# Masks as rows of the contraction, a doubled Q/K tile, and copies moved to ScalarE

## The edit

The masks become 64 rows at the head of the contraction: on the query side they hold an identity, on the key side the mask of a block. A key column needs another mask as upper half of one window than as lower half of the next, so the keys are kept twice (even and odd blocks), with the queries between, in one tile `QK` of 114 rows; there are two such tiles, used in turn. The mask matmuls go. In setup VectorE fills the padding and the rows from 96 on, and two DMAs copy the mask rows to all heads; the spreading of parts takes 16 DMAs per element, all on SyncE's queue, where it took 10 there and 2 on ScalarE's. The row maxima leave the gating chain, and the first quantization's scales enter it; the scaling by them and two copies go from VectorE to ScalarE. Some large tiles share memory, and four engines' loops are partly unrolled by two.

```diff
             def row_scores(...)
-                    pe.matmul(bank[:, 0:HG * KT], identb[:, :], mask_s[:, t:t + 1, :].broadcast_to([P, HG, KT]),
-                              start=True, stop=False, skip_group_check=True)
                     for h in range(HG):
                         for j in range(P // QT):
                             q0 = P * t + QT * j
+                            k0 = key_column(q0)
                             tile = pe.matmul(bank[QT * j:QT * j + QT, KT * h:KT * h + KT],
-                                             Q[0:ROWS, HG * hg + h, q0:q0 + QT], K[0:ROWS, HG * hg + h, q0:q0 + KT],
-                                             start=False, stop=(h == HG - 1), skip_group_check=True)
+                                             QK[o][0:PROWS, HG * hg + h, QC + q0:QC + q0 + QT],
+                                             QK[o][0:PROWS, HG * hg + h, k0:k0 + KT],
+                                             start=True, stop=True, skip_group_check=True)
             def key_scores(...)
-                pe.matmul(bank[:, :], identb[:, :], mask_t[:, min(n, 1):min(n, 1) + 1, :].broadcast_to([P, 8, WIN]),
-                          start=True, stop=False, skip_group_check=True)
...
             def fill_masks():   # before front_apply(0) in VectorE's program
-                put("K_empty", K[:, :, 0:WIN], 0.0)
-                put("mask_s", mask_s[:, :, :], 0.0)
-                put("mask_t", mask_t[:, :, :], 0.0)
+                put("mrows", mrows[:, WIN:], 0.0)
+                put("mrows_pad", mrows[:, 0:WIN], MASKED)
+                for qk_ in QK:
+                    put("QK", qk_[MROWS:KROWS, :, 0:WIN], 0.0)
+                    put("QK", qk_[96:KROWS, :, WIN:], 1.0)
             def fill_rest():    # after front_apply(0)
-                put("K", K[32:ROWS + 2, :, WIN:], 1.0)
...
             # SyncE, ahead of the first spreading
+            for qk_ in QK:
+                sp.dma_start(qk_[0:MROWS, :, :], mrows[:, None, :].broadcast_to([MROWS, H0, QKC]))\
+                    .then_inc(loaded["masks"], 16)
...
             def route(...)      # VectorE: after which link of the gating chain what is put
-                           16: lambda: rows is None or row_max(rows, 0), 18: lambda: gate(b, 2),
-                           19: lambda: rows is None or row_max(rows, 1), 20: lambda: gate_by_up(b, 2)}
+                           16: lambda: quant is None or ffn_quant(quant), 18: lambda: gate(b, 2),
+                           20: lambda: gate_by_up(b, 2)}
...
             # ScalarE takes over from VectorE
+            def ffn_scale1(b):
+                for t in range(T):
+                    nc.scalar.activation(big1[:, t, :], xn["l2"][:, t, :], ACT.Copy, scale=s1[:, t:t + 1])\
+                        .then_inc(sem["q1_big"], 1)
+            def values_in(b):
+                for h in range(HG):
+                    nc.scalar.activation(dst[:, :, (HG * D0 + D0) * h:(HG * D0 + D0) * h + D0], src[:, :, h, :], ACT.Copy)\
+                        .then_inc(sem["v_sb"], 1)
+            def mix_out(b):
+                nc.scalar.activation(M[:, :], MB[0][:, 0:P], ACT.Copy).then_inc(sem["m_sb"], 1)
```

More of the change, by code:

```diff
@@ L34 @@
 COMBOS = [(0, 0), (0, 1), (1, 0), (0, 2), (2, 0), (1, 1)]
-ROWS = len(COMBOS) * D0
+MROWS = WIN
+PROWS = MROWS + len(COMBOS) * D0
+KROWS = PROWS + 2
+KE = WIN
+QC = KE + S
+KO = QC + S
+QKC = KO + S
 HC = 4
@@ L83, in layers_kernel @@
         sem = {n: ctx.enter_context(nc.semaphore(n)) for n in COUNT}
-        loaded = {n: ctx.enter_context(nc.semaphore("ld_" + n)) for n in ("l0", "queries", "keys", "ffn", "l1", "sums", "moe")}
+        loaded = {n: ctx.enter_context(nc.semaphore("ld_" + n)) for n in ("l0", "masks", "queries", "keys", "ffn", "l1", "sums", "moe")}
         s_fill = ctx.enter_context(nc.semaphore("s_fill"))
@@ L112, in layers_kernel @@
         bo, bo1 = sb("bo_s", [P, P]), sb("bo1_s", [P, P])
-        w1, w2 = sb("w1_s", [P, HC * P]), sb("w2_s", [P, HC * P])
+        hs = sb("hs", [P, HC, S + 2])
+        hs_flat = hs[:, :, :].rearrange("p c s -> p (c s)")
+        w1, w2 = hs_flat[:, 0:HC * P], hs_flat[:, HC * P:2 * HC * P]
+        hct = sb("hct", [P, 2, HC, S])
+        hc, th = hct[:, 0, :, :], hct[:, 1, :, :]
+        inter = sb("inter", [P, MC, S])
         w1q, w2q = sb("w1q", [P, HC * P], BF16), sb("w2q", [P, HC * P], BF16)
         wabs, wmean, wrec = sb("wabs", [P, 2]), sb("wmean", [P, 2]), sb("wrec", [P, 2])
-        Wq, Wk, Wv, Wo = (sb(n, [P, C1, P]) for n in ("Wq_s", "Wk_s", "Wv_s", "Wo_s"))
+        Wq, Wk = (sb(n, [P, C1, P]) for n in ("Wq_s", "Wk_s"))
+        Wv, Wo = (hct[:, i, :, :].rearrange("p c (a j) -> p (c a) j", a=2) for i in range(2))
         qsum, qshift = sb("qsum", [P, C1]), sb("qshift", [P, C1])
@@ L147, in layers_kernel @@
         parts = sb("parts_s", [P, PARTS, 2, S], BF16)
-        Q = sb("Q", [ROWS + 2, H0, S], BF16)
-        K = sb("K", [ROWS + 2, H0, WIN + S], BF16)
+        QK = [sb(f"QK{i}", [KROWS, H0, QKC], BF16) for i in range(2)]
         V = sb("V", [P, NB, H0 // HG, HG, HG * D0])
-        mx = sb("mx", [P, H0, T])
-        nhl = sb("nhl", [H0 * T, 2, P], BF16)
+        mx = sb("mx", [P, T, H0])
+        nhl = sb("nhl", [H0, 2, S], BF16)
         PT = sb("PT", [P, 2, H0, WIN])
@@ L225, in layers_kernel @@
         N_MOE = 16 * (len(MOE_LOADS) + 1)
-        FILLS = ["mhalf", "eps", "pad", "ident", "identb", "K_empty", "mask_s", "mask_t", "K", "V", "denom", "ones",
-                 "pick", "cparts"] + ["denom_own"] * HG
-        CONSTS = ["ident", "identb"] + ["mask_s"] * 10 + ["mask_t"] * 3 + ["pick"] * PARTS
+        FILLS = ["mhalf", "eps", "pad", "ident", "identb", "mrows", "mrows_pad"] + ["QK"] * 4 + ["V", "denom",
+                 "ones", "pick", "cparts"] + ["denom_own"] * HG
+        CONSTS = ["ident", "identb"] + ["mrows"] * 5 + ["pick"] * PARTS
+        N_MASKS = 16 * 2
         def load(eng, group, tensors):
@@ L261, in load_ctx, with spread_parts, spread_max @@
                 sp.dma_start(ctxn[:, :, :], a["ctx"][b].rearrange("(t p) d -> p t d", p=P)).then_inc(sem["ctx_in"], 16)
[L263 to L274, removed]
+            def spread_parts(b, o):
+                have(sp, "st_ps", b - 2)
+                have(sp, "qk_sb", b, 1)
+                for part, made in enumerate((None, "split_mid", "parts")):
+                    if made:
+                        have(sp, made, b)
+                    for c, (pq, pk) in enumerate(COMBOS):
+                        rows = slice(MROWS + D0 * c, MROWS + D0 * c + D0)
+                        if pq == part and pk == part:
+                            sp.dma_start(QK[o][rows, :, KE:KO], parts[:, part, :, :]).then_inc(sem["qk_rows"], 16)
+                        elif pq == part:
+                            sp.dma_start(QK[o][rows, :, QC:KO], parts[:, part, 1, :]).then_inc(sem["qk_rows"], 16)
+                        elif pk == part:
+                            sp.dma_start(QK[o][rows, :, KE:QC], parts[:, part, 0, :]).then_inc(sem["qk_rows"], 16)
                         if pk == part:
-                            sp.dma_start(K[D0 * c:D0 * c + D0, :, WIN:], parts[:, pk, 1, :])\
-                                .then_inc(sem["qk_rows"], 16)
-            def spread_max(b):
+                            sp.dma_start(QK[o][rows, :, KO:QKC], parts[:, part, 0, :]).then_inc(sem["qk_rows"], 16)
+            def spread_max(b, o):
                 have(sp, "max_lo", b)
                 for part in range(2):
-                    sp.dma_start(Q[ROWS + part:ROWS + part + 1, :, :], nhl[:, part, :]).then_inc(sem["max_rows"], 16)
+                    sp.dma_start(QK[o][PROWS + part:PROWS + part + 1, :, QC:KO], nhl[:, part, :]).then_inc(sem["max_rows"], 16)
             def store(b):
@@ L300, in regroup, with iteration @@
                         sp.dma_start(dst[:, b_, :], src[b_:b_ + 1, :]).then_inc(s_rows, 16)
-            def iteration(t, nxt=True, nxt2=True, stage2=True):
+            def iteration(t, o, nxt=True, nxt2=True, stage2=True):
                 if nxt:
-                    spread_parts(t + 1)
+                    spread_parts(t + 1, 1 - o)
                 if nxt2:
@@ L320, in _ @@
             load_ctx(0)
-            spread_max(0)
-            spread_parts(1)
+            spread_max(0, 0)
+            spread_parts(1, 1)
             load_x(2)
@@ L328, in _ @@
             regroup()
[L329 to L334, removed]
+            spread_max(1, 1)
+            iteration(1, 1)
+            with sp.Fori(1, B // 2 - 1) as i:
+                iteration(i * 2, 0)
+                iteration(i * 2 + 1, 1)
+            iteration(B - 2, 0, nxt2=False)
+            iteration(B - 1, 1, nxt=False, nxt2=False)
             store(B - 1)
@@ L355, in make_masks @@
             def make_masks():
-                wait_made(pool, s_fill, FILLS, "mask_s")
-                for j in range(P // QT):
-                    m_ = mask_s[QT * j:QT * j + QT, :, :]
```

(134 more changed lines are left out.)

92 lines of the change are left out of this document (38 added, 54 removed).

## What the kernel has to compute

```python
# layer 0: sliding-window attention, 16 heads of width 8, blocks of 64 queries and 128 keys
scores = einsum('bhnrd,bhncd->bhnrc', qb, kc)
band = (c >= r) & (c <= r + 64)
valid = band & ((block > 0) | (c >= 64))
attn = softmax(where(valid, scores, -max))
out = einsum('bhnrc,bhncd->bhnrd', attn, vc);  x = x + out @ wo + bo
# quantized feed-forward: scale 127/max|x| per token, ternary weights, convolution over 3 tokens, silu
x = x + bit_linear(silu(conv(bit_linear(ln(x), w1))), w2)
# layer 1: linear attention with 16 heads of width 64, then a mixture of experts:
# sigmoid gate, best 2 of 4 groups, best 4 of 16 experts, and one shared expert
```

## The kernel as it stood

| | before |
|---|---|
| median of 3 runs | 480.87 us (477.0 to 481.67) |
| profiled execution | 476.49 us, span 474.8 us |
| TensorE matmul busy | 396.5 us (84%) |
| VectorE busy | 334.5 us (70%) |
| ScalarE busy | 174.5 us (37%) |
| GpSimd busy | 111.6 us (24%) |
| mean granted TensorE clock | 0.921 of full speed |

### Its profile

How to read it: one execution, slowest core, us unless ns; L and a number is a source line. 1 busy time by engine, 2 the same in 40 slices (tenths; PEclk the granted TensorE clock), 3 DMA queues, 4 the chain that set the end, 5 groups by cost and what they waited for, 6 DMA issues and landing times.

```text
span 474.8 us, 14063 instructions
## 1 busy us (share of the span) xinstructions
PE 396.5 (84%) x5356; PEld 291.3 (61%) x5356; DVE 334.5 (70%) x1122; ACT 174.5 (37%) x378; POOL 111.6 (24%) x182
## 2 busy tenths in 40 slices
PE   3277797798899889988998899889988998895577
PEld 2146461576587658765876577757775776485466
DVE  4935137677887788778877876789677967767463
ACT  1111340272338223823472337234633352433023
POOL 4600021012151215121522141224122401140204
PEclk9656799799999999999999989999999999978569
DMA  3750039106100510052005200440033000000000
GB/s 140 184 144 3 0 39 202 28 5 65 37 14 3 68 35 4 9 58 41 1 12 53 47 0 12 39 61 0 12 38 40 0 14 3 2 1 11 2 0 12
DMA packets 25251, 17.09 MB, mean 36 GB/s; under 512 B 2944, under 2 KB 23936, under 8 KB 25216
## 3 DMA queue, kind: packets, MB, share of 16 engines
q1 hardware_dynamic: 22176, 12.96, 16.3%
q10 hardware_dynamic: 3040, 3.67, 3.9%
HBM read 9.02 MB, written 1.05 MB: 21 GB/s over the span
## 4 chain that ended last, share of the span: by engine, by line
issue 33%; PE 27%; DVE 23%; POOL 9%; ACT 2%; SPq 2%; DMA 1%; DVEq 1%; POOLq 0%; ACTq 0%
POOL l_rs_s L392 4%; PE A L730 4%; PE A L727 4%; PE O L749 3%; DVE l_xn_s L1116 2%; DVE inter L1362 2%; DVE ga L1356 2%; SPq L300 2%; PE M L834 2%; DVE mx L1141 2%; POOL inter L421 1%; PE F L908 1%; POOL l_ve_s L389 1%; PE M L997 1%; PE F L876 1%
## 5 line engine op out<-in xcount | busy, mean ns | idle before, releaser
L421 POOL TENSOR_TENSOR inter<-inter,cbs 128x256 f32<-128x256 f32 x64 | 44.9, 729 | 102.3 <-ACT cbs L569 89.7
L389 POOL TENSOR_TENSOR l_ve_s<-l_mv_s,eps 128x2 f32<-128x2 f32 x32 | 6.3, 197 | 179.9 <-DVE l_mv_s L1111 179.9
L495 ACT ACTIVATE PT<-A 128x512 f32<-128x512 f32 x64 | 37.3, 595 | 18.8 <-PE A L730 17.3
L908 PE MATMUL F<-md_s,inter 128*128 128x128 f32 x288 | 42.6, 283 | 0.5 <-POOL inter L421 0.5
L1141 DVE TENSOR_REDUCE mx<-A 128x4 f32<-128x384 f32 x64 | 35.3, 552 | 9.8 <-PE A L707 9.4
L908 PEld LDWEIGHTS F<-md_s,inter 128*128 128x128 f32 x288 | 38.2, 194 | 4.5 <-POOL inter L421 2.2
L1116 DVE TENSOR_SCALAR l_xn_s<-x_s,l_mv_s,l_rs_s 128x128 f32<-128x128 f32 x64 | 25.0, 432 | 17.9 <-POOL l_rs_s L392 17.9
L834 PE MATMUL M<-PG,AT 128*128 128x128 f32 x256 | 36.8, 285 | 0.0
L561 ACT ACTIVATE gth<-M 128x256 f32<-128x256 f32 x48 | 18.4, 383 | 43.8 <-PE M L877 43.8
L702 PE MATMUL A<-mask_s,identb 128*128 128x384 bf16 x64 | 23.0, 360 | 12.7 <-DVE mx L1141 8.6
L876 PE MATMUL M<-x4T,mg_s 128*128 128x256 f32 x96 | 33.2, 429 | 0.2 <-DVE inter L1362 0.2
(11 more groups left out here) (241 smaller groups left out, 864.5 us busy)
## 6 DMA issues: line engine op xcount, KB each, us to landing
Q<-parts_s SPq DMA_DIRECT2D x40, 64.0 KB
K<-parts_s SPq DMA_DIRECT2D x40, 64.0 KB
x_s<-in_x SPq DMA_DIRECT2D x8, 128.0 KB, 2.2
ctxT_s<-in_ctxT SPq DMA_DIRECT2D x8, 128.0 KB, 2.2
ctx_all<-in_ctxT SPq DMA_DIRECT2D x1, 1024.0 KB, 9.3
ctxn<-in_ctx SPq DMA_DIRECT2D x8, 128.0 KB, 2.2
out<-y SPq DMA_DIRECT2D x8, 128.0 KB, 1.9
mg_s<-in_mg SPq DMA_DIRECT2D x1, 576.0 KB, 6.7
```

Source lines behind the costliest of these rows:

```text
L421: pool.tensor_tensor(inter[:, c, :], inter[:, c, :], cbs[:, c % 4, :], ALU.mult)\
L495: nc.scalar.activation(PT[:, n % 2, 8 * (k % 2):8 * (k % 2) + 8, :].rearrange("p h q -> p (h q)"), A[k % 2][:, :], ACT.Exp).then_inc(sem[" ...
L908: last = pe.matmul(Y[:, P * t:P * t + P], inter[:, c, P * t:P * t + P], md[:, c, :], start=(c == 0 and t == 0), stop=(c == MC - 1), skip_g ...
```

## Forecast, written ahead of the run

The prediction took the steady iteration to be bound mostly by TensorE (busy 44.12 of 48.2 us). It summed 480.9 - 24 (iterations) - 5 (setup and first-iteration masks) + 23 (setup fills and copies) = 475 us, range 464 to 488.

## On the chip

The edit cost 12.4% of the run time.

The changed kernel takes 545.03 us (median of 4 runs, 536.34 to 553.03) against 481.27 us; the ratio is 1.124, with a 95% interval of 1.107 to 1.141. Some executions of every kernel are slower than the rest at a lower granted clock, so ratios are taken over the faster ones alone, while medians take all, and the profiled execution of the changed kernel, 546.51 us, is one of the slower. The profiled execution has a span of 544.8 us, 70.0 us more than the 474.8 us before.

A forecast was written before the change was run, and what follows sets the result against it.

The forecast's parts named there:

- 24 us gained in seven iterations: Steady iterations: sixteen mask matmuls leave each, and with copies moved to ScalarE 3.4 us per iteration is gained, 24 over seven.
- 5 us by masks that leave the setup and the first iteration: Before the second iteration: setup saves 2 us of masks and the first iteration 3 us.
- 23 us lost in the setup: Setup: fills ahead of the first normalization move everything behind it by about 21 us; mask copies may add 1 to 2.
- The fills: Setup on VectorE: 12,288 columns of ones written twice, 10.4 us each, ahead of the first normalization, delaying row scores about 21 us.
- The mask copies: Setup DMAs: copies of the masks, 1.7 MB each, may add 1 to 2 us.
- The gain per iteration: Steady iteration: of 4.6 us of mask matmul issue (2.5 key, 2.1 row), 3.4 us was expected back.
- The step that failed: Ahead of the hidden layer's turn: VectorE waits 2.15 us for TensorE, so nearly 2 us of the key masks is real gain.
- the reason that the prediction names itself: Gating chain: loses two maxima (about 0.5 us each), gains four quantization operations (1.1 us); TensorE then waits for it.
- The named rival: TensorE, waiting for gating, falls behind full clock: 1.5 us gained per iteration, 488 us; slower by over 1% had chance 0.25.

## Review

### Why the prediction was wrong: a setup that lost 44 us and not 18, and a gain of 24 us that did not come

The prediction was 475 us: 24 us gained in seven iterations and 5 us by masks that leave the setup and the first iteration, against 23 us lost in the setup. Up to the second iteration that is a loss of 18 us. Measured were 545.03 us against 481.27. The main cause is the setup: in the profiled executions the second iteration starts at 132.25 us instead of 88.54, 43.7 of the 70.0 us by which the span grew. The largest single part is the filling of the two Q/K tiles with ones ahead of the first normalization. The other 26.3 us came where 24 were to be gained, from the second iteration on.

**The fills: right in mechanism, too small in size.** The prediction saw that 24,576 columns of ones would be written before the first normalization and priced them by a fill's recorded 3.47 us per 4,096 columns. The normalization moved from 7.32 to 33.56 us, 26.2 us and not 21, because each fill also has a gap ahead of it that its record leaves out (2.6 us ahead of 10.30, 0.91 ahead of 3.47). Written ahead of the normalization in the kernel before, with nothing else of the change, the same columns make it 505.77 us against 480.25, and move its second iteration by 29.0 us. Replaced in the changed kernel by a small row that a DMA copies, they bring its second iteration forward by 24.9 us.

**The mask copies: the term that failed most in the setup.** They were given 1 to 2 us, with no row behind it. But they can't start before the fills have ended, since SyncE waits for the fills first, and all that is spread over the partitions goes through the same queue behind them: two copies of 1,664 KB, which land 11.6 and 24.4 us after their issue. An issue that takes 0.61 us in a quiet queue took up to 4.55 us, and ScalarE, which issues loads of its own meanwhile, each for up to 2.65 us, stood idle for 5.96 us ahead of its split. With the fills gone, copying the second tile's masks later brought the row scores from 53.98 to 44.61 us. So of the 48.9 us by which row scores were late, 22.8 go with the fills, 9.4 with one of the two copies, and 16.7 remain with the other copy and the wider spreading; how these last two share is open. The 5 us for masks that leave the setup and the first iteration may have come: from the first row scores to the second iteration it is 55.5 us instead of 60.7, but no run shows that the masks are the reason.

**The gain per iteration: 3.4 us forecast, nothing measured.** The masks did leave: TensorE is busy for about 42 us of a quiet iteration instead of 44. But that iteration takes 48.39 to 49.63 us where it took 48.2 to 48.3. The step that failed is the one that took VectorE's 2.15 us wait for TensorE ahead of the turn of the hidden layer for "nearly 2 us" of gain. In the kernel before (this iteration starts at 285.24):

```profile
293.15 0.62 ACT L521 ACTIVATE th_s<-hc 128x512 f32<-128x512 f32 x1
293.81 0.69 DVE L1221 SCALAR_TENSOR_TENSOR hc<-th_s,hc 128x512 f32<-128x512 f32 x1 [0.47 <-ACT th_s L521]
295.96 1.09 PE L790 MATMUL F<-ident,hc 128*128 128x128 f32 x8
...
322.15 0.31 PE L884 MATMUL M<-identb,cparts 128*96 128x128 bf16 x2 [0.29 <-DVE cparts L1348]
```

VectorE has the turn's input ready at 294.50, so an earlier TensorE could turn it at most 1.5 us earlier; the rest of the 2.15 us is the turn itself. And the change puts the next element's projections before the two tanh on ScalarE, which no term of the sum held. In the changed kernel (start at 348.31, turn at 359.78 behind a wait of 0.91 us for VectorE):

```profile
358.25 0.67 ACT L530 ACTIVATE hct<-hct 128x512 f32<-128x512 f32 x1
```

So the second tanh starts 9.94 us into the iteration where it had started at 7.91, and the turn comes at 11.47 where it had come at 10.72. With ScalarE's order put back the turn comes 9.8 to 10.0 us into the iteration, and the quickest iteration takes 47.8 us. It does not go much lower, for the reason that the prediction names itself, without its price: once the row maxima no longer hold TensorE up, it waits for the chain that makes the gating weights. That wait is 3.0 us in every full iteration of the changed kernel from the second on and was 0.2 to 0.5 us before; the weights are turned 36.5 to 37.5 us into a quiet iteration, where it was 36.9. And the projections were early for a reason: the doubled tile is spread by sixteen DMAs instead of twelve, and with the projections behind the tanh TensorE waits up to 4.4 us for these rows in four iterations, and 3.0 us for the gating in others. The masks' time is thus turned into one wait or the other. No run took the quantization out of the gating chain again, so what its operations add there is not shown.

**What was not in the sum.** ScalarE's wait for the regrouped rows ahead of the second iteration (their new tile shares memory with the hidden layer) left TensorE idle for 5.49 us. And TensorE stands still three times for 11.2 us in all where no engine and no DMA is named. The three iterations that hold the 5.49 us and the two longest of these waits (4.61 and 3.81 us) are together 27.1 us longer than before, which is all that was lost from the second iteration on. The loops' unrolling alone, tried on the kernel before, makes one such wait of 4.04 us and costs 0.7% (0.2 to 1.1%), so it is no main cause. The waits in the middle of the loop's body stand where the spreading keeps the DMA engines at 0.62 to 0.63 of their time, and the longest fell from 4.61 to 1.53 us when the spreading came later, though the DMA engines' share during it was 0.64 all the same; that instruction fetch and spreading get in each other's way there is a guess, and the cause of these waits stays open. The named rival, a lower clock that leaves 1.5 us per iteration (488 us), is there in part, the clock of the full iterations being 0.84 to 0.97 instead of 0.97 to 1.00. What the clock alone costs was not taken apart: with the projections put back behind the tanh and the wait for the regrouped rows moved, the kernel needed 389.7 us from the second iteration on instead of 412.6, 22.9 of the 26.3 us lost there, and 21.6 of these came in the three iterations named, through shorter waits and a clock of 0.91 to 0.97 in them instead of 0.84 to 0.91. Up to 10 us of the 26.3 may be scatter, as the quickest execution took 536.34 us and the profiled one 546.51.

With the row of ones, the second tile's masks later and ScalarE's order put back together, the kernel took 496.05 us, still 2.8% (1.0 to 4.5%) above the kernel before. Its second iteration starts 15.6 us later than before, and from there to the end it takes 387.3 us instead of 386.3: the loss that is left is in the setup, and of the 24 us nothing is gained.

### What to carry to other kernels

Constant rows and doubled tiles are paid for in the setup, on the engine that fills them and in the queue that copies them, and whatever the first stage needs stands behind them: price them from start to start, and put what only the second buffer needs behind the first use. A matmul taken from the busiest engine is worth what the next chain leaves of it; ask first which other engine's order the change moves, for here projections put ahead of a tanh held back the turn of the hidden layer by 1.5 us, and with them put back the gating chain and the spreading took what the masks had left. When a change widens what DMAs must spread, look at what was moved forward to make room for it.

### What the runs showed of the hardware that was not expected

The row of a fill is shorter than the time the fill takes. Six fills of 4,096 bf16 columns in a row have records of 3.47 us and starts 4.38 us apart (1.07 ns per column); the fill of 12,288 has 10.30 us and 2.61 us ahead of it (1.05 ns per column). Zeros went out as half as many 32-bit elements (0.48 us for 1,024 bf16 columns as 512), ones did not. The Trainium skill says in "VectorE: DVE Perf Modes", section "Zero memsets can be issued as uint32 (trn2)", that a memset takes one cycle per element whatever its type and that zeros can be packed so. The rows agree: 2,048 zeros of 32 bits in the kernel before take 1.10 ns each (1.76 us behind a gap of 0.49), the bf16 ones 1.05 to 1.07, so ones pay for each element.

Instruction blocks rose from 22 to 43 with the loops of TensorE unrolled, 45 in the kernel before unrolled. The Trainium skill, "Runtime: NRT & Kernel Launch", section "Instruction fetch mechanics", gives TensorE room for 2,048 instructions, filled in blocks of 256, and calls the cost of a block mostly hidden. The count of blocks agrees with a loop that no longer fits (some 1,280 matmuls and weight loads per iteration, two iterations in the body). The longer program alone would be 10 blocks more, an estimate from some 2,600 matmuls and weight loads and the 256 to a block of that page of the Trainium skill; the others would be the body fetched again, which no row shows. That the cost is hidden does not hold for the 4.04 us at the loop's return, which came with the unrolling alone; whether the 4.61 and 3.81 us of the changed kernel are fetch is not shown.

After such a wait TensorE also runs slowly for a while: behind the 4.61 us of standing still, as behind the 4.04 us in the unrolled kernel before, the granted clock is 0.50, the lower of its two levels (1.2 instead of 2.4 GHz).

```profile
260.00:262.00 2.00, 2.00 (x47) 1.63 (x42) 0.58 (x3) 0.00 (x0) 0.00 (x0) 0.50 0.60 76
```
